# Splitting VectorE's chains, GpSimd's subtractions and the two norms in the second stage of a fused decoder block

### Which function is being tuned?

```python
def layer_norm(x, w, b):
    mu = jnp.mean(x, axis=-1, keepdims=True)
    var = jnp.mean(jnp.square(x - mu), axis=-1, keepdims=True)
    return (x - mu) * jax.lax.rsqrt(var + EPS) * w + b
# layer 0, 16 heads, q from layer_norm(x); out = softmax(q k^T * scale, masked) v
hidden = out @ cproj_w + cproj_b + residual
y = layer_norm(hidden, ln2_w, ln2_b)
y = jax.nn.gelu(y @ fc_w + fc_b, approximate=True)      # 256 -> 1024
x = hidden + y @ proj_w + proj_b                         # 1024 -> 256
# layer 1, 32 heads of 8, 8 key/value heads
q = x @ Wq + bq; k = ctx @ Wk + bk; v = ctx @ Wv + bv
attn = softmax(q k^T * scale + encoder_attention_mask)   # 32 x 32 x 56 x 1500
x = (attn v) @ Wo + bo + x
return (x - mean) * rsqrt(var + EPS) * gamma + beta
```

### What does the change do?

- `split_max`: five instructions, three of them with two tensor operands, become six reductions with one tensor operand each.
- Newton steps: `scalar_tensor_tensor` becomes `tensor_scalar` with per-partition scalars.
- Each of GpSimd's four subtractions of 1500 columns becomes three of 500.
- Each of the two norms stands in three slots in a row instead of one: moments, root, result.
- gelu's square moves from VectorE to ScalarE, and its buffer is `act_t` itself.
- The addition of `bp` to the residual moves from VectorE to GpSimd (`bias_residual`).
- The slots of the middle block's later steps move by one.

```diff
-    MID = {"sums": 1, "o_t": 4, "cproj": 9, "y_t": 13, "fc0": 18, "fc1": 20, "proj": 24, "x_t": 27, "q": 29}
+    MID = {"sums": 1, "o_t": 4, "cproj": 9, "y_t": 13, "fc0": 18, "fc1": 20, "proj": 25, "x_t": 28, "q": 30}
...
             def split_mask(n):
...
-                nc.gpsimd.tensor_tensor(rest[rows], f[rows], m[rows, 0:LK], ALU.subtract).then_inc(s_ms, 1)
+                for c in thirds:
+                    nc.gpsimd.tensor_tensor(rest[rows, c], f[rows, c], m[rows, c], ALU.subtract).then_inc(s_ms, 1)
...
+            def bias_residual(p):
+                pool.wait_ge(s_hid, p + 1)
+                wait(pool, s_x1, p)
+                nc.gpsimd.tensor_tensor(hid_b[0:S], hid[0:S], bp[0:S], ALU.add).then_inc(s_hb, 1)
...
+            def square_fc(p, h):
+                act.wait_ge(s_fx, 4 * (2 * p + h + 1))
+                wait(act, s_mp, p)
+                nc.scalar.activation(act_t[:, 4 * h:4 * h + 4, :], fx[h][:], ACT.Square).then_inc(s_fsq, 1)
...
             def split_max(w):
...
-                nc.vector.tensor_tensor(neg_rest[:], neg_max[:], parts[:, :, 0], ALU.subtract).then_inc(s_nm, 1)
-                nc.vector.tensor_tensor(parts[:, :, 1], neg_max[:], parts[:, :, 0], ALU.subtract).then_inc(s_nm, 1)
-                dve.wait_ge(s_nm, g + 4)
-                nc.vector.tensor_tensor(parts[:, :, 2], neg_rest[:], parts[:, :, 1], ALU.subtract).then_inc(s_np, 1)
+                nc.vector.tensor_reduce(neg[:, :, 1], parts[:, :, 0:1], AX.X, ALU.max, negate=True).then_inc(s_nm, 1)
+                dve.wait_ge(s_nm, g + 3)
+                with nc.allow_low_precision(reason="a part of the split: what it rounds off is in the next part"):
+                    nc.vector.tensor_reduce(parts[:, :, 1], neg[:, :, 0:2], AX.X, ALU.add).then_inc(s_nm, 1)
+                dve.wait_ge(s_nm, g + 4)
+                nc.vector.tensor_reduce(neg[:, :, 2], parts[:, :, 1:2], AX.X, ALU.max, negate=True).then_inc(s_nm, 1)
+                dve.wait_ge(s_nm, g + 5)
+                with nc.allow_low_precision(reason="the last part of the split"):
+                    nc.vector.tensor_reduce(parts[:, :, 2], neg[:], AX.X, ALU.add).then_inc(s_np, 1)
...
                 for three in (3.0, 12.0, 768.0):
-                    step(nc.vector.scalar_tensor_tensor(out=square[0:S], in0=rs[0:S], scalar=rs[0:S, 0:1], in1=scaled[0:S],
-                                                        op0=ALU.mult, op1=ALU.mult))
+                    step(nc.vector.tensor_scalar(square[0:S], rs[0:S], rs[0:S, 0:1], scaled[0:S, 0:1], ALU.mult, ALU.mult))
                     dve.wait_ge(s_dv, steps[0])
-                    step(nc.vector.scalar_tensor_tensor(out=rs[0:S], in0=square[0:S], scalar=-three, in1=rs[0:S],
-                                                        op0=ALU.add, op1=ALU.mult))
+                    step(nc.vector.tensor_scalar(rs[0:S], square[0:S], -three, rs[0:S, 0:1], ALU.add, ALU.mult))
                     dve.wait_ge(s_dv, steps[0])
...
             def gelu_argument(p, h):
...
-                nc.vector.tensor_tensor(g[:], x[:], x[:], ALU.mult).then_inc(s_fw, 1)
...
                 for m in middles(p, "cproj", at - 1):
                     hidden(m)
+                for m in middles(p, "cproj", at - 2):
+                    inverse_root(aggr, rstd, L0.eps)
+                for m in middles(p, "cproj", at - 3):
+                    normalize_rows(y_n, hid, aggr, rstd, s_yn)
...
                 for m in lasts(p, "oproj", at - 1):
                     final_rows(m)
+                for m in lasts(p, "oproj", at - 2):
+                    inverse_root(aggr1, rstd1, ly.eps)
+                for m in lasts(p, "oproj", at - 3):
+                    store_rows(m)
```

More of the change, by code:

```diff
@@ L1128, in fused1 @@
     T_AT = ({11: 0, 12: 1, 14: 2}, {6: 0, 7: 1, 10: 2})
-    MID = {"sums": 1, "o_t": 4, "cproj": 9, "y_t": 13, "fc0": 18, "fc1": 20, "proj": 24, "x_t": 27, "q": 29}
-    MID_FIRST = {"sums": 1, "o_t": 2, "cproj": 3, "y_t": 5, "fc0": 6, "fc1": 8, "proj": 12, "x_t": 14, "q": 15}
+    MID = {"sums": 1, "o_t": 4, "cproj": 9, "y_t": 13, "fc0": 18, "fc1": 20, "proj": 25, "x_t": 28, "q": 30}
+    MID_FIRST = {"sums": 1, "o_t": 2, "cproj": 3, "y_t": 6, "fc0": 7, "fc1": 8, "proj": 12, "x_t": 13, "q": 14}
     LAST = {"sums": 5, "o_t": 8, "oproj": 15}
@@ L1162, in fused1 @@
         pair_max = two("pair_max", [128, 4, NCH])
-        neg_max, neg_rest = sb("neg_max", [128, 4]), sb("neg_rest", [128, 4])
+        neg = sb("neg", [128, 4, 3])
         neg_parts = two("neg_parts", [128, 4, 3], BF16)
@@ L1173, in fused1 @@
         inv, o_n, o_t = sb("inv", [128, 16]), sb("o_n", [128, D]), sb("o_t", [128, KT, S])
-        hid, y_n, y_t = sb("hid", [128, D]), sb("y_n", [128, D]), sb("y_t", [128, KT, S])
+        hid, hid_b, y_n, y_t = sb("hid", [128, D]), sb("hid_b", [128, D]), sb("y_n", [128, D]), sb("y_t", [128, KT, S])
         stats, aggr, rstd = sb("stats", [128, 6]), sb("aggr", [128, 2]), sb("rstd", [128, 1])
-        fx, fg, act_t = two("fx", [128, 4, S]), sb("fg", [128, 4, S]), sb("act_t", [128, MF, S])
+        fx, act_t = two("fx", [128, 4, S]), sb("act_t", [128, MF, S])
         scaled, square = sb("scaled", [128, 1]), sb("square", [128, 1])
@@ L1204, in fused1 @@
         s_outst = [sem(f"output_stored{i}") for i in range(2)]
-        s_xb, s_outb, s_yf = sem("x_biased"), sem("out_biased"), sem("y_final")
+        s_xb, s_hb, s_outb, s_yf = sem("x_biased"), sem("residual_biased"), sem("out_biased"), sem("y_final")
         s_sum, s_on, s_op, s_ot = sem("sums_gathered"), sem("o_normed"), sem("o_transposed"), sem("o_t_done")
@@ L1208, in fused1 @@
                                          sem("y_t_done"))
-        s_fc, s_fx, s_fw, s_fg, s_act = (sem("fc_projected"), sem("fc_biased"), sem("gelu_argument_done"),
-                                         sem("tanh_done"), sem("gelu_done"))
+        s_fc, s_fx, s_fsq, s_fw, s_fg, s_act = (sem("fc_projected"), sem("fc_biased"), sem("fc_squared"),
+                                                sem("gelu_argument_done"), sem("tanh_done"), sem("gelu_done"))
         s_mp, s_x1, s_xp, s_xt = sem("mlp_projected"), sem("out_done"), sem("out_transposed"), sem("x_t_done")
@@ L1284, in load_stack @@
                 x, p = n % 2, n // 2
-                sp.wait_ge(s_kp, 4 * (n + 1))
+                sp.wait_ge(s_kp, 8 * (n + 1))
                 wait(sp, s_scored, SLOTS * (w - 3))
@@ L1293, in load_stack @@
                                  "d r h t -> (d r) h t")).then_inc(s_stack[s], 16)
-                sp.wait_ge(s_m2, n + 1)
+                sp.wait_ge(s_m2, 3 * (n + 1))
                 sp.dma_start(stack_k[s][3:3 + LQ, :, 0:LK],
@@ L1345, in _ @@
             pool.wait_ge(s_init, MEMSETS)
+            thirds = [slice(c * CH, (c + 1) * CH) for c in range(NCH)]
             def split_mask(n):
@@ L1351, in split_mask @@
                 nc.gpsimd.tensor_scalar(f[:], f[:], -BIG, None, ALU.max).then_inc(s_ms, 1)
-                pool.wait_ge(s_ms, 4 * n + 1)
+                pool.wait_ge(s_ms, 6 * n + 1)
                 wait(pool, s_scored, SLOTS * UB * (n - 1))
                 nc.gpsimd.tensor_copy(m[:, 0:LK], f[:]).then_inc(s_ms, 1)
-                pool.wait_ge(s_ms, 4 * n + 2)
-                nc.gpsimd.tensor_tensor(rest[rows], f[rows], m[rows, 0:LK], ALU.subtract).then_inc(s_ms, 1)
-                pool.wait_ge(s_ms, 4 * n + 3)
+                pool.wait_ge(s_ms, 6 * n + 2)
+                for c in thirds:
+                    nc.gpsimd.tensor_tensor(rest[rows, c], f[rows, c], m[rows, c], ALU.subtract).then_inc(s_ms, 1)
+                pool.wait_ge(s_ms, 6 * n + 5)
                 nc.gpsimd.tensor_copy(m[rows, 0:LK], rest[rows]).then_inc(s_ms, 1)
-                pool.wait_ge(s_ms, 4 * n + 4)
-                nc.gpsimd.tensor_tensor(mask_p2[x][rows], rest[rows], m[rows, 0:LK], ALU.subtract).then_inc(s_m2, 1)
-                pool.wait_ge(s_m2, n + 1)
+                pool.wait_ge(s_ms, 6 * n + 6)
+                for c in thirds:
+                    nc.gpsimd.tensor_tensor(mask_p2[x][rows, c], rest[rows, c], m[rows, c], ALU.subtract).then_inc(s_m2, 1)
+                pool.wait_ge(s_m2, 3 * n + 3)
             def split_keys(n):
@@ L1369, in split_keys @@
                 nc.gpsimd.tensor_copy(parts[:, 0], src).then_inc(s_kp, 1)
-                pool.wait_ge(s_kp, 4 * n + 1)
-                nc.gpsimd.tensor_tensor(rest, src, parts[:, 0], ALU.subtract).then_inc(s_kp, 1)
-                pool.wait_ge(s_kp, 4 * n + 2)
+                pool.wait_ge(s_kp, 8 * n + 1)
+                for c in thirds:
+                    nc.gpsimd.tensor_tensor(rest[:, c], src[:, c], parts[:, 0, c], ALU.subtract).then_inc(s_kp, 1)
+                pool.wait_ge(s_kp, 8 * n + 4)
                 nc.gpsimd.tensor_copy(parts[:, 1], rest).then_inc(s_kp, 1)
-                pool.wait_ge(s_kp, 4 * n + 3)
-                nc.gpsimd.tensor_tensor(parts[:, 2], rest, parts[:, 1], ALU.subtract).then_inc(s_kp, 1)
```

(66 more changed lines are left out.)

1 line of the change is left out of this document (added).

### Where does the old version spend its time?

One profiled execution on the slowest core, in us unless ns is written; L12 is line 12 of the kernel. 1 busy time (PEld: TensorE's weight loads), 2 busy tenths in 40 slices (PEclk: granted clock), 3 DMA queues, 4 the chain that ended last, 5 costly groups with the idle time before them and its releaser, 6 DMA issues.

```text
span 3625.3 us, 104181 instructions
## 1 busy us (share of the span) xinstructions
PE 3298.3 (91%) x43840; PEld 2003.6 (55%) x43840; DVE 2169.7 (60%) x5244; ACT 1512.5 (42%) x3351; POOL 1461.3 (40%) x1170
## 2 busy tenths in 40 slices
PE   2899999999999999569999999999999999999998
PEld 1466665566665566335555555555555555555555
DVE  4444444444444444257777677676777667777775
ACT  0233333333333333225454444454444444444444
POOL 0654444455555444053432334333343433334340
PEclk7999999999999999779999899999999989989998
DMA  5677766676677766422332332333233223323221
GB/s 134 155 165 164 163 152 149 150 169 150 156 160 161 158 147 146 112 76 73 98 79 75 88 86 75 85 94 88 78 90 87 73 82 89 95 69 96 75 66 28
DMA packets 294266, 402.06 MB, mean 111 GB/s; under 512 B 177768, under 2 KB 197096, under 8 KB 293800
## 3 DMA queue, kind: packets, MB, share of 16 engines
q1 hardware_dynamic: 268696, 384.79, 44.0%
q10 hardware_dynamic: 25104, 10.61, 1.4%
HBM read 149.91 MB, written 16.52 MB: 46 GB/s over the span
## 4 chain that ended last, share of the span: by engine, by line
PE 43%; DVE 13%; issue 2%; ACTq 1%; ACT 0%; DMA 0%; POOL 0%; DVEq 0%
PE a_mx L1695 9%; PE a_ex L1709 8%; PE a_pv L1734 8%; PE a_ex L1712 7%; DVE a_mx L1542 6%; PE a_pj L1746 4%; PE a_pj L1783 3%; PE a_pj L1776 2%; DVE a_square L1581 2%; PE a_pj L1756 1%; PE a_pj L1764 1%; PE a_ex L1721 1%; DVE a_neg_parts L1557 1%; DVE a_pair_max L1542 1%; ACTq L1423 0%
## 5 line engine op out<-in xcount | busy, mean ns | idle before, releaser
L1542 DVE CUSTOM_DVE_ANT_0 a_mx<-a_mx,a_mask_f 128x500 f32<-128x500 f32 x1536 | 1000.2, 707 | 533.8 <-PE a_mx L1695 531.8
L1440 ACT ACTIVATE a_probs<-a_ex 128x448 f32<-128x448 f32 x1536 | 734.7, 544 | 798.6 <-PE a_ex L1712 798.5
L984 DVE TENSOR_REDUCE a_neg_max<-a_mx 128x1 f32<-128x1500 f32 x256 | 440.4, 1720 | 607.5 <-PE a_mx L1008 607.5
L1712 PE MATMUL a_ex<-a_stack_q,a_stack_k 112*128 112x224 bf16 x3072 | 577.1, 270 | 0.0
L1709 PE MATMUL a_ex<-a_i,a_stack_m 120*128 120x448 bf16 x1536 | 575.1, 374 | 0.3 <-ACT a_stack_q L1459 0.3
L1695 PE MATMUL a_mx<-a_stack_k,a_stack_q 48*128 48x500 bf16 x1536 | 453.3, 389 | 101.5 <-DVE a_pair_max L1542 100.0
L932 ACT ACTIVATE a_probs<-a_ex 128x448 f32<-128x448 f32 x768 | 363.3, 548 | 411.4 <-PE a_ex L1020 411.4
L1074 PE MATMUL a_pj<-a_ctxt,a_w_sb 128*128 128x512 f32 (+1 forms) x768 | 375.0, 611 | 63.1 <-DVE a_identb L953 38.0
L1734 PE MATMUL a_pv<-a_probs,a_v_sb 128*9 128x112 f32 x12288 | 419.4, 268 | 0.0
L1712 PEld LDWEIGHTS a_ex<-a_stack_q,a_stack_k 112*128 112x128 bf16 x3072 | 313.7, 102 | 163.4 <-issue 29.0
L1060 PE MATMUL a_pj<-a_w_sb,a_ctxt 128*128 128x256 f32 (+1 forms) x1536 | 387.3, 395 | 15.0 <-issue 5.4
(11 more groups left out here) (131 smaller groups left out, 4141.3 us busy)
## 6 DMA issues: line engine op xcount, KB each, us to landing
a_stack_k<-a_k_parts SPq DMA_DIRECT2D x384, 375.0 KB
a_ctxt<-in_ctx_t SPq DMA_DIRECT2D x64, 1500.0 KB, 6.7
a_stack_k<-a_mask_p SPq DMA_DIRECT2D x128, 328.1 KB
a_stack_k<-a_k_parts SPq DMA_DIRECT2D x768, 46.9 KB
a_mask_f<-in_amask SPq DMA_DIRECT2D x64, 328.1 KB
a_kmask<-in_kmask SPq DMA_DIRECT2D x32, 187.5 KB, 6.7
a_stack_q<-q_stack SPq DMA_DIRECT2D x64, 84.0 KB
q_stack<-a_q_parts SPq DMA_DIRECT2D x192, 28.0 KB, 1.9
```

The lines of the kernel that those rows point to most:

```text
L984: nc.vector.tensor_reduce(neg_max[w % 2][:, pair:pair + 1], mx[:, :, 0:CH], AX.XY, ALU.max, negate=True).then_inc(s_mxd, 1)
L1440: nc.scalar.activation(probs[slot % NP][:], ex[slot % 3][:, 0:COLS], ACT.Exp).then_inc(s_exp, 1)
L1542: nc.vector.tensor_tensor_reduce(out=mx[c][:, 0:CH], in0=mx[c][:, 0:CH], in1=mask_f[x][:, c * CH:(c + 1) * CH], scale=1.0, scalar=-3.40282 ...
L1712: mm = nc.tensor.matmul(dst[:, g * 4 * LQ:(g + 1) * 4 * LQ], stack_k[s][0:ROWS_EXP, g, keys], stack_q[s][0:ROWS_EXP, 4 * g:4 * g + 4, 0:LQ ...
```

### What were the times without the change?

| what | value |
|---|---|
| time, median of 3 | 3617.64 us |
| the profiled execution's own time, its span | 3627.08 us, 3625.3 us |
| TensorE busy (matmul), whole span | 3298.3 us, 91% |
| VectorE, ScalarE, GpSimd busy | 60%, 42%, 40% |
| stretch 1800 to 2220 us: TensorE busy, granted clock | 396.14 of 420 us, 0.93 |
| 2220 to 2640 us | 403.14 of 420 us, 0.95 |
| 2640 to 3060 us | 398.99 of 420 us, 0.93 |
| 3060 to 3480 us | 395.94 of 420 us, 0.93 |
| 3480 to 3600 us | 116.59 of 120 us, 0.94 |
| granted clock in the first stage, 400 to 800 and 800 to 1200 us | 0.99, 1.00 |

### What was predicted before the run?

TensorE bounds the second stage, losing time behind VectorE's row maxima and through its clock. Waits -58, clock -90 and -6 outside the stretch take 3618 to 3464 us; allowing for remaining stalls, 3475 us was likeliest, range 3430 to 3545.

### Did it help?

Run time went down by 4.9%.

The changed kernel takes 3439.23 us (median of 4 runs, 3432.26 to 3440.26), the kernel before 3616.99 us beside it: a ratio of 0.9506, 95% interval 0.949 to 0.9523. The predicted 3475 us was 36 us too high, and the range of 3430 to 3545 us holds the time.

The account below looks back on a forecast made before the run.

Parts of the forecast that it names:

- TensorE waits only for the row maxima, and pays twice, in idle time and in clock: Second stage, 1800 to 3600 us: all TensorE's listed waits, 87.9 us, end with a row maximum; long stalls also slow its clock.
- The sum: Second stage: waits 87.9 to 30 us (-58), clock 0.94 to about 0.99 (-90), -6 outside the stretch; 3618 - 154 gives 3464.
- VectorE is held off while GpSimd subtracts: Second stage: tiny two-operand VectorE instructions take 676 and 837 ns because GpSimd's 1500-column subtraction, 3031 ns, holds them off.
- Forms with one tensor operand are free of it: VectorE's small steps: a form with one tensor operand takes 154 ns, without the delays of two-operand forms.
- Forms first, spreading second: VectorE: removing two-operand delays spares 59 and 55 us; norms, one third per slot, no longer make one burst.
- Gelu's square off VectorE as a gain: Gelu's square, 0.62 us and 26 times, leaves VectorE for ScalarE, which is under half busy there.
- The rival, a hold per GpSimd instruction so that thirds triple the occasions: VectorE held once per GpSimd instruction, more stalls at gelu and query split, clock 0.93, about 3635 us; slower: chance 0.03.

### Why was the prediction right, and where its steps were off?

**The main cause.** VectorE's small instructions were held while GpSimd ran its mask and key splits, that is, they did not end before the GpSimd instruction that was running. Each held group (what VectorE does between the row maxima of two slots) delayed the next maxima, TensorE stood still for them, and its clock dropped to half behind the stall. The lesser cause is the length of the undivided norms, on which the holds came on top. The number that shows the first: with GpSimd's splits cut to 4 columns and VectorE's code left as it was (so that the split parts are mostly zero), the kernel took 3452.33 us instead of 3616, 0.9554 of the time, and the last subtraction of the maxima fell from 676 to 169 ns. The change as a whole took 0.9506. In the kernel before, the granted clock stands at half in 26 stretches between 1700 and 3400 us; 19 of them begin behind a group in which something was held, 7 behind the first norm, where nothing was.

- *TensorE waits only for the row maxima, and pays twice, in idle time and in clock.* Right. Its busy time fell by 113.8 us for the same 43840 matmuls and its idle time by 73.0 us, together the 186.8 us of the span. The clock gave more than the waits.
- *The sum.* Both large terms were too small. The waits were to fall from 87.9 to 30 us, by 58; 20.8 were left, 10.2 for the maxima and 10.6 for the feed-forward's sum, so they fell by 67. The clock was to reach 0.99, worth 90 us; it reached 1.00, and TensorE's busy time fell by 113.8 us over the whole span. The sum itself gave 3464 us; I then added 11 us for stalls that might still lower the clock. Only two short stretches at half clock were left between 1700 and 3400 us, so 3475 us was 36 us above the measured 3439.
- *VectorE is held off while GpSimd subtracts.* Too narrow. It is held under GpSimd's casts and one-operand maxima too: the last subtraction of the maxima took 1.39 us under casts against 3.00 under subtractions, and in the changed kernel the query split's first subtraction took 2.65 us on average, 13 times of 13, under the mask's maximum.
- *Forms with one tensor operand are free of it.* Wrong for one: the norm's last step, float32 and 256 columns from SBUF to SBUF, took 2.08 us under a subtraction, 0.41 without. Reductions and steps of one column stayed at or below 273 ns under anything. The prediction had taken the 154 ns of a one-column step as the price of the form; the new first half of a Newton step takes 273 ns.
- *Forms first, spreading second.* The prediction put the 59 + 55 us of VectorE time that the forms save in front. With the forms alone the kernel took 3576 us (1.1%), with the norms spread alone 3526 us (2.6%), with both 3430 us (5.0%). Either alone leaves stalls behind which the clock falls, up to twice in a pair of sequences (24 and 18 stretches at half clock, against 26); with both there are none. The forms also cost something: a Newton step's halves are 273 + 214 ns against 220 + 159 unheld, 0.3 us more in a norm.
- *Gelu's square off VectorE as a gain.* Not seen. Forms and spread norms alone give 3430 us, with thirds 3425, the whole change 3439. The moved slots put the query split's first subtraction under the mask's maximum, a GpSimd instruction of 1500 columns (392 to 2646 ns, 29 us of VectorE over 13 pairs) and gelu's steps under the key's subtractions, and TensorE waits 10.6 us behind the feed-forward's sum, which it does in no kernel without them. The two stretches at half clock that the changed kernel has left begin behind a query split held 3.1 us. No run moves gelu's square, the addition and the slots one by one, so what each costs is not shown.
- *Thirds.* They mend what the moved slots bring: the changed kernel with whole subtractions takes 3502 us, 62 us more, while without the moved work they change 3430 to 3425 us, within the intervals. With whole subtractions two of gelu's steps in one slot are held 2.95 and 1.85 us, and the clock falls behind them in every pair; with thirds they take 1.05 and 1.55 us, and it does not.
- *The rival, a hold per GpSimd instruction so that thirds triple the occasions.* The occasions did grow: gelu's last step was held 26 times of 26 with thirds and 13 times of 26 with whole subtractions. But a hold ends with the one instruction that is running, so its mean fell from 1784 to 1245 ns, and with forms and spread norms the thirds did not lengthen the kernel. As a loss it is ruled out.

Why the forms alone gave so little is told by the trace of that kernel: 12 of its 24 stretches at half clock begin behind the first norm, a group of 4.25 us with nothing held, and 12 behind the second, whose last step is held about 2.1 us; TensorE stands 1.7 to 2.0 us behind each. With GpSimd's splits cut short and the old forms, the same first norm takes 3.92 us, TensorE stands about 1.6 us, and the clock fell behind 5 of 13. What stays open is the time that each half of the loss costs: no run has the forms alone with the second norm's last step unheld.

### What carries over to other kernels?

When a tiny VectorE instruction's mean is several times that of its neighbours, set each of its executions against what GpSimd was running at its start: two means, one unheld and one that ends with GpSimd's instruction, are a hold and not a cost of the operation. Price a stall of TensorE with the clock behind it. Try edits together as well as alone: here one edit gained 1.1%, the other 2.6%, and both together 5.0%, as each alone left stalls behind which the clock fell. Moving an instruction to another slot is a change of its neighbour on GpSimd too, so look at the means of untouched lines after every move.

### What did the runs show that I had not expected?

- The clock fell behind clusters of short waits. In the changed kernel with whole subtractions no listed wait is above 1.3 us and there are still 14 stretches at half clock; ahead of each, TensorE had stood in three waits close together, 1.30 + 0.26 + 0.26 = 1.82 us in all. With forms and spread norms such a cluster comes once, at 3372 us; before it TensorE stands at most 0.38 us behind a group, and there is no fall. The size of the stall does not decide alone: with GpSimd's splits short, 5 of 13 like stalls of about 1.6 us were followed by a fall and 8 were not, and this case does not show what parts them.
- A one-operand tensor_scalar of 256 float32 columns is held under GpSimd (0.41 to 2.08 us), one of a single column with two per-partition scalars is not (273 ns each time). The Trainium skill ("SBUF — State Buffer", the section "Who interferes with whom") counts tensor_scalar among the forms that can enter a two-port mode and then contend with GpSimd, when the operands allow it; the 256-column step agrees.
- A hold did not always last until the end that the profile gives GpSimd's instruction. The query split begins at 2650.42 us and takes 2.90 us, to 2653.32, while the mask's maximum runs on to 2649.90 + 3.98 = 2653.88 us. All 13 ended 0.57 us before it. The profile's spans of GpSimd are rough, so whether the hold or the span is at fault is not shown.

The two rows, in order of time in the kernel after, VectorE:

```profile
2650.42 2.90 DVE L1656 TENSOR_TENSOR a_q_rest<-a_q,a_q_parts 128x224 f32<-128x224 f32 x1
```

and GpSimd:

```profile
2649.90 3.98 POOL L1353 TENSOR_SCALAR a_mask_f<-a_mask_f 128x1500 f32<-128x1500 f32 x1 [22.22 <-DMA a_mask_f<-in_amask]
```
